# A graph layer's last gathers: SyncE fetches the rows of four columns, one row per transfer, with row numbers from registers

## Chip, cores and metric

The kernel runs on one core of a Trainium2 chip. The metric is the device time of one execution in microseconds (us); less is better. Engines are named as in the profile: PE is TensorE (PEld its weight loads), DVE is VectorE, ACT is ScalarE, POOL is GpSimd, SP is SyncE. A letter q behind an engine (POOLq, SPq, ACTq) stands for its instruction queue: register steps, waits and the issuing of DMAs.

## The reference

One relational graph layer with 3125 nodes of 128 features, 32 relations and 53125 edges. In short:

```python
h = relu(layernorm(x))
table = einsum('nd,rdo->rno', h, weight_relation)     # a row of 128 for each relation and node
msg = table[edge_type, node_of_edge] * edge_weight[:, None]
out = x + segment_sum(msg, target_of_edge, 3125) + h @ root
```

## The kernel before

The work has two stages. In the first, TensorE makes the table of all products (100 units of 128 nodes by 8 relations), ScalarE scales each unit into one of four staging buffers, and SyncE stores it in memory; meanwhile VectorE sorts the edges by target node into 416 columns of 128 edges (one edge per partition) and works out the number of the table row that each edge needs, `row_idx[128, 416]`.

In the second stage the columns are summed, one after another. For each column:

- GpSimd fetches the 128 rows of the column with one indirect DMA into a ring of 104 slots (`gather`, line 438; two columns make a batch, and the semaphores `gathered[0]` to `gathered[3]` take turns by batch);
- ScalarE weighs the rows by the edge weights, `m_hi` (`high`, line 583), after a wait for the column's batch;
- VectorE makes the rest of the product that `m_hi` rounds away, `m_lo` (`low`, line 1074);
- VectorE (three columns of four, `sel`, line 1086) or ScalarE (every fourth column, lines 594 and 597, two steps) makes the selection matrix that says which target node each edge goes to; it spans only the window of nodes that the column can hold, some 580 wide in the middle and under 400 for the last dozen columns;
- TensorE adds `m_hi` and `m_lo` times the selection to the sums (line 754).

A bank of sums that no later column touches is copied, turned and added to `x` (lines 1101, 765, 1107), and SyncE stores it to the output (lines 390 and 394).

GpSimd's order is written out by hand. It gathers the first 90 columns as soon as the first 28 units of the table are stored, if none of them needs a later unit; then it waits for the whole table (`table_stored`) and gathers the rest. The first lap around the ring (104 columns) is straight code; the three laps after it are a loop, `Fori(1, LAPS)` at line 476. Before a slot is filled again, `idx_ready` says that VectorE has used its old content and put in the new row numbers.

SyncE's queue, in order: the loads of the inputs, the 100 table stores (line 383), the output stores as their banks are ready, and at last waits for all stores.

`w_lo` holds the low part of the weights for the table; after the last unit nobody reads it. A branch decides by the data whether windows can be used; what is told above is the branch that runs here. The other one has loops over the columns, which the change alters as well, and isn't run.

Of the kernel before, what the change touches and what calls it, by code (L numbers as in the profile page):

```python
# [32 lines left out]
F32 = mybir.dt.float32  # L33
# [9 lines left out]
P = 128  # L43
# [35 lines left out]
STAGE = 4  # L79
# [36 lines left out]
MISS = 1e-6  # L116

# [39 lines left out]
def build(nc, x, src, dst, edge_type, edge_weight, w_rel, root, limits, out):  # L157

    table_rows = nc.dram_tensor("table", (GROUPS * P * RELS, FEAT), F32, kind="Internal").ap()
    first_rows = table_rows[0:FIRST_ROWS, :]  # L160
    window = windows()
# [31 lines left out]
    with ctx:  # L193
# [44 lines left out]

        act_sel = w_hi[:, 0:2 * WIDE].rearrange("p (s c) -> p s c", c=WIDE)
# [45 lines left out]
        used_by = [max([v for v in range(u) if set(banks_of[v]) & set(banks_of[u])], default=None) for u in range(UNITS)]  # L285

# [58 lines left out]
        out_ready = sem("out_ready")  # L345
        out_stored = sem("out_stored")
# [7 lines left out]
        @block.sync  # L354
        def _(sp):
            for i, a in enumerate((src, dst, edge_type)):
                sp.dma_start(e_int[0:WIDE_ROWS, i, :],
                             a[0:WIDE_ROWS * SLOTS].rearrange("(p c) -> p c", c=SLOTS)).then_inc(edges_in, 16)

            def load_x(k):  # L360
                sp.dma_start(x_sb[:, k * per:(k + 1) * per, :],
                             x[k * per * P:(k + 1) * per * P, :].rearrange("(g p) f -> p g f", p=P)).then_inc(x_in[k], 16)

            def load_w(q):
                t0, n = STEPS[q]
                sp.dma_start(w_raw[:, t0 * FEAT:(t0 + n) * FEAT].rearrange("d (r o) -> d r o", o=FEAT),
                             w_rel[t0:t0 + n].rearrange("r d o -> d r o")).then_inc(w_in[q], 16)

            load_x(0)
            load_w(0)  # L370
            for k in range(1, X_PARTS):
                load_x(k)
            sp.wait_ge(pads_ready, 5)
            for a, b in ((0, WIDE_TAIL), (WIDE_TAIL, TAIL_NODES)):
                sp.dma_start(x_sb[a:b, FULL_GROUPS, :],
                             x[FULL_GROUPS * P + a:FULL_GROUPS * P + b, :]).then_inc(x_in[-1], 16)
            for q in range(1, len(STEPS)):
                load_w(q)


            for u, (t0, n, g) in enumerate(units):
                sp.wait_ge(prod_copied, u + 1)
                sp.dma_start(table_rows[u * UNIT_ROWS:(u + 1) * UNIT_ROWS, :].rearrange("(n r) f -> n (r f)", r=n),
                             stage[:, u % STAGE, 0:n * FEAT]).then_inc(stored[u % STAGE], 16)

            for k, b in enumerate(done):
                g = b * BANK // P
                sp.wait_ge(out_ready, k + 1)
                if g < FULL_GROUPS:
                    sp.dma_start(out[g * P:(g + 4) * P, :].rearrange("(g p) f -> p g f", p=P),  # L390
                                 x_sb[:, g:g + 4, :]).then_inc(out_stored, 16)
                else:
                    for a, e in ((0, WIDE_TAIL), (WIDE_TAIL, TAIL_NODES)):
                        sp.dma_start(out[g * P + a:g * P + e, :], x_sb[a:e, g, :]).then_inc(out_stored, 16)
            for s in range(STAGE):
                sp.wait_ge(stored[s], 16 * len(range(s, UNITS, STAGE)))
            sp.wait_ge(out_stored, 16 * (len(banks) + 1))

        @block.gpsimd
        def _(pool):  # L400
# [55 lines left out]
            def later_lap(lap, b, from_rows=table_rows):  # L456
                if b % WAVES == 0:
                    pool.wait_ge(idx_ready, (lap - 1) * (RING // BODY) + b // WAVES + 2)
                pool.wait_ge(gathered[b % WAVES], lap * (16 * BATCH * PER_LAP // WAVES) + 16 * BATCH * (b // WAVES))
# [16 lines left out]
            with pool.Fori(1, LAPS) as lap:  # L476
                for b in range(PER_LAP):
                    later_lap(lap, b)

        @block.scalar  # L480
        def _(act):
# [96 lines left out]
            def high(t, slot, u, first):  # L578
                if u % BATCH == 0:
                    act.wait_ge(gathered[u // BATCH], t * (16 * BATCH // BODY) + (16 * BATCH))  # L580
                if not (first and u < MRING):
                    act.wait_ge(col_summed, t + (u - MRING + 1))
                nc.scalar.activation(m_hi[:, u % MRING, :], ring[:, bass.ds((slot + u) * FEAT, FEAT)],  # L583
# [20 lines left out]
            with act.If(is_long > 0):  # L604
# [4 lines left out]
                for lap in range(LAPS):  # L609
                    with act.Fori(max(1, lap * LAP_BODIES), (lap + 1) * LAP_BODIES) as body:  # L610
                        for u in range(BODY):
                            high(body * BODY, (body - lap * LAP_BODIES) * BODY, u, False)
            with act.Else():
                def weigh(c):
                    t = c // BODY * BODY
                    high(t, t % RING, c % BODY, c < BODY)
# [195 lines left out]
        def _(dve):  # L812
# [257 lines left out]
            def low(t, slot, u):  # L1070
                dve.wait_ge(hi_ready, t + (u + 1))
                if u % BATCH == 0:
                    dve.wait_ge(gathered[u // BATCH], t * (16 * BATCH // BODY) + (16 * BATCH))
                nc.vector.scalar_tensor_tensor(  # L1074
                    m_lo[:, u % MRING, :], ring[:, bass.ds((slot + u) * FEAT, FEAT)],
# [37 lines left out]
            with dve.If(is_long > 0):  # L1113
                for lap in range(LAPS):
                    start = lap * LAP_BODIES

                    def long_body(body, first):
                        t, slot = body * BODY, (body - lap * LAP_BODIES) * BODY
                        for u in range(BODY):
                            low(t, slot, u)  # L1120
# [11 lines left out]
                    with dve.Fori(start, (lap + 1) * LAP_BODIES) as body:  # L1132
                        long_body(body, False)

# [4 lines left out]
            with dve.Else():  # L1139
                copied = turned_out = 0  # L1140
                for c, (lo, hi) in enumerate(window):
# [5 lines left out]
                    low(c // BODY * BODY, c // BODY * BODY % RING, c % BODY)  # L1147
# [33 lines left out]
```

## Time and profile before

| | us |
|---|---|
| median of 3 runs | 634.21 |
| lowest and highest | 633.91, 635.82 |
| profiled execution, its own time | 629.61 |
| its span | 627.7 |
| POOL busy in the span | 423.8 |
| DVE busy in the span | 541.8 |
| PE busy in the span | 568.1 |

The span is the time from the first to the last instruction of one profiled execution. All positions in the text are counted in us from the start of this span. In a group of instructions, "idle before" is the time in which the engine had nothing to do just before them, with what ended it.

### The profile page before, as it was taken

The numbers are of one execution on the slowest core, as the hardware profiler recorded it, in microseconds if no ns is written. First come the engines' busy times: TensorE is split into PE (matmuls) and PEld (weight loads), VectorE is DVE, ScalarE is ACT, GpSimd is POOL, SyncE is SP. The second block draws the span as 40 slices with busy tenths as digits, with TensorE's granted clock in tenths as the row PEclk, the third lists the DMA queues.
The fourth block names the chain that finished last, engine by engine and source line by source line (L and its number), as shares of the span: only waits on it lengthen the run. The fifth ranks groups of instructions, "written<-read, shape, count | busy, mean of one in ns | idle before, by whom it ended". The sixth has DMA issues, their size and how long they took to land.

```text
span 627.7 us, 9242 instructions
## 1 busy us (share of the span) xinstructions
PE 568.1 (91%) x2782; PEld 451.3 (72%) x2782; DVE 541.8 (86%) x1187; ACT 435.9 (69%) x765; POOL 423.8 (68%) x433
## 2 busy tenths in 40 slices
PE   3999999999996999999999999998988999778974
PEld 2777667788664778887888877777777777667842
DVE  5989997998803999999999999999999999666663
ACT  2687777666775876777767888878788787555542
POOL 3300077777776777777777777777777777777772
PEclk9999999999996999999999999999999999765565
DMA  9667899999995212212121222121122221222221
GB/s 236 206 262 290 353 347 367 353 335 350 379 389 190 52 50 53 54 47 52 50 52 51 52 52 55 52 70 49 52 70 53 68 51 51 67 55 51 54 67 43
DMA packets 39159, 86.77 MB, mean 138 GB/s; under 512 B 8634, under 2 KB 19240, under 8 KB 39108
## 3 DMA queue, kind: packets, MB, share of 16 engines
q1 hardware_dynamic: 25332, 58.32, 24.3%
q0 software_dynamic: 13312, 27.29, 17.0%
q10 hardware_dynamic: 464, 0.54, 0.4%
q8 instruction: 24, 0.39, 0.3%
q14 instruction: 27, 0.22, 0.1%
HBM read 32.09 MB, written 54.03 MB: 137 GB/s over the span
## 4 chain that ended last, share of the span: by engine, by line
POOL 27%; issue 27%; PE 23%; DMA 16%; DVE 3%; ACT 2%; POOLq 1%; ACTq 0%
POOL ring L438 27%; DMA ring<-table,ring_idx 12%; PE psum L706 7%; PE psum L708 6%; PE psum L707 6%; DMA table<-stage 4%; ACT stage L562 2%; PE psum L661 1%; DVE sel L1086 1%; DMA ring<-in_edge_type 1%; PE psum L670 1%; DVE m_lo L1074 1%; PE psum L723 0%; PE psum L722 0%; PE psum L721 0%
## 5 line engine op out<-in xcount | busy, mean ns | idle before, releaser
L438 POOL DMA_INDIRECT ring<-table,ring_idx x416 | 412.8, 992 | 169.9 <-issue 116.1
L1086 DVE TENSOR_SCALAR sel<-iota,src_abs 128x582 fp32r<-128x582 uint16 (+38 forms) x312 | 292.7, 938 | 5.1 <-issue 4.7
L754 PE MATMUL psum<-sel,m_hi 128*128 128x512 f32 (+45 forms) x733 | 198.2, 365 | 36.4 <-DVE m_lo L1074 30.6
L754 PEld LDWEIGHTS psum<-sel,m_hi 128*128 128x128 f32 x733 | 120.0, 202 | 92.8 <-DVE m_lo L1074 84.1
L754 PE MATMUL psum<-sel,m_lo 128*128 128x512 f32 (+45 forms) x733 | 179.2, 339 | 0.0
L1074 DVE SCALAR_TENSOR_TENSOR m_lo<-ring,wgt,m_hi 128x128 fp32r<-128x128 f32 x416 | 133.3, 339 | 52.4 <-ACT m_hi L583 32.3
L583 ACT ACTIVATE m_hi<-ring,wgt 128x128 fp32r<-128x128 f32 x416 | 135.6, 388 | 49.4 <-DMA ring<-table,ring_idx 43.5
L562 ACT ACTIVATE stage<-psum,rstd 128x1024 f32<-128x1024 f32 x100 | 111.4, 1117 | 48.4 <-PE psum L708 40.1
L594 ACT ACTIVATE stage<-iota,src_abs 128x582 f32<-128x582 uint16 (+33 forms) x104 | 91.7, 881 | 70.0 <-PE psum L754 70.0
L754 PEld LDWEIGHTS psum<-sel,m_lo 128*128 128x128 f32 x733 | 128.0, 205 | 8.6
L597 ACT ACTIVATE w_hi<-stage,one 128x582 fp32r<-128x582 f32 (+33 forms) x104 | 92.1, 885 | 3.4
L706 PE MATMUL psum<-w_hi,hT_hi 128*128 128x512 f32 x200 | 84.9, 425 | 3.1 <-ACT stage L562 2.8
L708 PE MATMUL psum<-w_hi,hT_lo 128*128 128x512 f32 x200 | 78.7, 393 | 0.0
L707 PE MATMUL psum<-w_lo,hT_hi 128*128 128x512 f32 x200 | 78.3, 392 | 0.0
L754 PE MATMUL psum<-w_hi,m_hi 128*128 128x512 f32 (+47 forms) x245 | 60.2, 340 | 0.0
L754 PE MATMUL psum<-w_hi,m_lo 128*128 128x512 f32 (+47 forms) x245 | 59.8, 338 | 0.0
L706 PEld LDWEIGHTS psum<-w_hi,hT_hi 128*128 128x128 f32 x200 | 37.5, 188 | 26.4 <-issue 20.5
L754 PEld LDWEIGHTS psum<-w_hi,m_lo 128*128 128x128 f32 x245 | 42.6, 205 | 2.8
L754 PEld LDWEIGHTS psum<-w_hi,m_hi 128*128 128x128 f32 x245 | 42.3, 204 | 3.3 <-issue 0.4
L708 PEld LDWEIGHTS psum<-w_hi,hT_lo 128*128 128x128 f32 x200 | 37.5, 188 | 8.6
L707 PEld LDWEIGHTS psum<-w_lo,hT_hi 128*128 128x128 f32 x200 | 37.7, 189 | 6.2 <-issue 1.2
L1056 DVE COPY_PREDICATED wgt<-ring,wgt 128x208 f32<-128x208 uint8 (+1 forms) x42 | 20.4, 487 | 1.4
(111 smaller groups left out, 277.2 us busy)
## 6 DMA issues: line engine op xcount, KB each, us to landing
table<-stage SPq DMA_DIRECT2D x100, 512.0 KB, 4.2
ring<-table,ring_idx POOLq DMA_INDIRECT x416
ring<-in_L_gnn_weight_relation SPq DMA_DIRECT2D x4, 512.0 KB, 6.9
x_sb<-in_x SPq DMA_DIRECT2D x3, 512.0 KB, 8.2
out<-x_sb SPq DMA_DIRECT2D x6, 256.0 KB
limit<-limits ACTq DMA_DIRECT2D x1, 208.0 KB, 7.0
ring<-in_src SPq DMA_DIRECT2D x1, 192.0 KB
ring<-in_dst SPq DMA_DIRECT2D x1, 192.0 KB
```

What stands on the lines that cost most here:

```text
L438: nc.gpsimd.indirect_dma_start(out=rows[:, s, :], out_offset=None, in_=from_rows, in_offset=bass.IndirectOffsetOnAxis(ap=ring_idx[:, s:s + ...
L562: nc.scalar.activation(stage[:, u % STAGE, 0:n * FEAT], prod_of(u), ACT.Copy, scale=rstd[:, g:g + 1]).then_inc(prod_copied, 1)
L583: nc.scalar.activation(m_hi[:, u % MRING, :], ring[:, bass.ds((slot + u) * FEAT, FEAT)], ACT.Copy, scale=wgt[:, bass.ds(t + u, 1)]).then_i ...
L594: nc.scalar.activation(dist[:, 0:hi - lo], iota[:, 0, lo:hi], ACT.Square, scale=-1.0, bias=src_abs[:, c:c + 1]).then_inc(dist_ready, 1)
L597: nc.scalar.activation(act_sel[:, n % 2, 0:hi - lo], dist[:, 0:hi - lo], ACT.Relu, scale=-1.0, bias=one[:]).then_inc(act_sel_ready, 1)
L706: nc.tensor.matmul(bank, hT_hi[:, nodes], w_hi[:, cols], start=True, stop=False)
L707: nc.tensor.matmul(bank, hT_hi[:, nodes], w_lo[:, cols], start=False, stop=False)
L708: last = nc.tensor.matmul(bank, hT_lo[:, nodes], w_hi[:, cols], start=False, stop=True)
L754: last = nc.tensor.matmul(acc[:, a:e], part[:, c % MRING, :], chosen[:, a - lo:e - lo], start=False, stop=False, skip_group_check=True)
L1056: nc.vector.copy_predicated(wa, sw, wb).then_inc(replay_step, 1)
L1074: nc.vector.scalar_tensor_tensor(m_lo[:, u % MRING, :], ring[:, bass.ds((slot + u) * FEAT, FEAT)], wgt[:, bass.ds(t + u, 1)], m_hi[:, u % ...
L1086: return nc.vector.tensor_scalar(sel[:, slot, 0:hi - lo].rearrange("p (t c) -> p t c", c=third), some, src_abs[:, c:c + 1], None, ALU.is_e ...
```

## The change

SyncE gets a new block between the last table store and the first output store. It writes the row numbers of columns 404 to 407 from `row_idx` to memory (128 partitions of four numbers), waits until all table stores have landed, reads the 512 numbers back as one line of one partition (`sp_idx`, in `w_lo`), and then, in groups of 16, loads them into its registers and issues one DMA for each: one row of 512 bytes from the table to its place in `late_rows` (also in `w_lo`). Each of the 512 DMAs adds to one semaphore, `late_rows_in`.

GpSimd leaves out the two batches of these columns, and the last lap becomes straight code. The counts that `gathered` is waited for fall by what was left out (`fewer`). ScalarE's `high` and VectorE's `low` read columns 404 to 407 from `late_rows`, after a wait for all 512 rows. The waits for the table stores move from the end of SyncE's queue to the new block.

```diff
--- before.py
+++ after.py
@@ -114,6 +114,11 @@
+LATE_COLS = range(404, 408)
+SP_COLS = len(LATE_COLS)
+LOADS = 16
+STATIC_BODIES = (COLS - LATE_COLS.start // BODY * BODY) // BODY
+assert SP_COLS % BATCH == 0 and LATE_COLS.start % BATCH == 0 and COLS - LATE_COLS.start < RING
@@ -158,6 +163,7 @@
+    late_idx = nc.dram_tensor("late_idx", (P, SP_COLS), U32, kind="Internal").ap()
@@ -236,6 +242,8 @@
+        late_rows = w_lo[:, 0:SP_COLS * FEAT].bitcast(F32).rearrange("p (s f) -> p s f", f=FEAT)
+        sp_idx = w_lo[0:1, SP_COLS * FEAT:SP_COLS * (FEAT + P)].bitcast(U32)
@@ -283,6 +291,12 @@
+
+        def late_of(c):
+            return late_rows[:, c - LATE_COLS.start, :] if c in LATE_COLS else None
+
+        def fewer(c):
+            return 16 * len([b for b in LATE_COLS if b < c // BATCH * BATCH and b // BATCH % WAVES == c // BATCH % WAVES])
@@ -343,6 +357,9 @@
+        late_idx_out = sem("late_idx_out")
+        late_idx_in = sem("late_idx_in")
+        late_rows_in = sem("late_rows_in")
@@ -383,6 +400,21 @@
+            sp.wait_ge(decode, 1)
+            sp.dma_start(late_idx, row_idx[:, LATE_COLS.start:LATE_COLS.stop]).then_inc(late_idx_out, 16)
+            for s in range(STAGE):
+                sp.wait_ge(stored[s], 16 * len(range(s, UNITS, STAGE)))
+            sp.wait_ge(late_idx_out, 16)
+            sp.dma_start(sp_idx, late_idx.rearrange("p s -> (p s)").rearrange("(o c) -> o c", o=1)).then_inc(late_idx_in, 16)
+            sp.wait_ge(late_idx_in, 16)
+            for r0 in range(0, P * SP_COLS, LOADS):
+                _, found = nc.values_load_multi_w_load_instructions(
+                    sp_idx[0:1, r0:r0 + LOADS], [mybir.EngineType.SP], min_val=0, max_val=GROUPS * P * RELS - 1,
+                    skip_runtime_bounds_check_because="a row of the table by its making: type below 32, node below 3125")
+                for r, row in enumerate(found, r0):
+                    sp.dma_start(late_rows[r // SP_COLS:r // SP_COLS + 1, r % SP_COLS, :],
+                                 table_rows[bass.ds(row, 1), :]).then_inc(late_rows_in, 16)
+
@@ -392,8 +424,6 @@
-            for s in range(STAGE):
-                sp.wait_ge(stored[s], 16 * len(range(s, UNITS, STAGE)))
@@ -456,7 +486,8 @@
-                pool.wait_ge(gathered[b % WAVES], lap * (16 * BATCH * PER_LAP // WAVES) + 16 * BATCH * (b // WAVES))
+                pool.wait_ge(gathered[b % WAVES], lap * (16 * BATCH * PER_LAP // WAVES) + 16 * BATCH * (b // WAVES)
+                             - (fewer(lap * RING + b * BATCH) if lap is LAPS - 1 else 0))
@@ -473,9 +504,12 @@
-            with pool.Fori(1, LAPS) as lap:
+            with pool.Fori(1, LAPS - 1) as lap:
+            for b in range(PER_LAP):
+                if (LAPS - 1) * RING + b * BATCH not in LATE_COLS:
+                    later_lap(LAPS - 1, b)
@@ -575,12 +609,15 @@
-            def high(t, slot, u, first):
-                if u % BATCH == 0:
-                    act.wait_ge(gathered[u // BATCH], t * (16 * BATCH // BODY) + (16 * BATCH))
+            def high(t, slot, u, first, rows_of=None, less=0):
+                if rows_of is not None:
+                    act.wait_ge(late_rows_in, 16 * P * SP_COLS)
+                elif u % BATCH == 0:
+                    act.wait_ge(gathered[u // BATCH], t * (16 * BATCH // BODY) + (16 * BATCH - less))
-                nc.scalar.activation(m_hi[:, u % MRING, :], ring[:, bass.ds((slot + u) * FEAT, FEAT)],
+                nc.scalar.activation(m_hi[:, u % MRING, :],
+                                     ring[:, bass.ds((slot + u) * FEAT, FEAT)] if rows_of is None else rows_of,
@@ -607,13 +644,15 @@
-                    with act.Fori(max(1, lap * LAP_BODIES), (lap + 1) * LAP_BODIES) as body:
+                    with act.Fori(max(1, lap * LAP_BODIES), (lap + 1) * LAP_BODIES - lap // (LAPS - 1) * STATIC_BODIES) as body:
+                for c in range(COLS - STATIC_BODIES * BODY, COLS):
+                    high(c // BODY * BODY, c // BODY * BODY % RING, c % BODY, False, late_of(c), fewer(c))
-                    high(t, t % RING, c % BODY, c < BODY)
+                    high(t, t % RING, c % BODY, c < BODY, late_of(c), fewer(c))
@@ -1067,12 +1106,14 @@
-            def low(t, slot, u):
+            def low(t, slot, u, rows_of=None, less=0):
-                if u % BATCH == 0:
-                    dve.wait_ge(gathered[u // BATCH], t * (16 * BATCH // BODY) + (16 * BATCH))
+                if rows_of is not None:
+                    dve.wait_ge(late_rows_in, 16 * P * SP_COLS)
+                elif u % BATCH == 0:
+                    dve.wait_ge(gathered[u // BATCH], t * (16 * BATCH // BODY) + (16 * BATCH - less))
-                    m_lo[:, u % MRING, :], ring[:, bass.ds((slot + u) * FEAT, FEAT)],
+                    m_lo[:, u % MRING, :], ring[:, bass.ds((slot + u) * FEAT, FEAT)] if rows_of is None else rows_of,
@@ -1114,10 +1155,10 @@
-                    def long_body(body, first):
+                    def long_body(body, first, late=False):
-                            low(t, slot, u)
+                            low(t, slot, u, *((late_of(t + u), fewer(t + u)) if late else ()))
@@ -1129,8 +1170,11 @@
-                    with dve.Fori(start, (lap + 1) * LAP_BODIES) as body:
+                    with dve.Fori(start, (lap + 1) * LAP_BODIES - lap // (LAPS - 1) * STATIC_BODIES) as body:
+                    if lap == LAPS - 1:
+                        for body in range(COLS // BODY - STATIC_BODIES, COLS // BODY):
+                            long_body(body, False, True)
@@ -1144,7 +1188,7 @@
-                    low(c // BODY * BODY, c // BODY * BODY % RING, c % BODY)
+                    low(c // BODY * BODY, c // BODY * BODY % RING, c % BODY, late_of(c), fewer(c))
```

## Rows read from the trace of the kernel before

**Rows 1.** Costliest groups: line, engine, operation, count | busy, mean ns | idle before, releaser

```profile
L438 POOL DMA_INDIRECT ring<-table,ring_idx x416 | 412.8, 992 | 169.9 <-issue 116.1
```

**Rows 2.** Chain that ended last, by engine, share of the span

```profile
POOL 27%; issue 27%; PE 23%; DMA 16%; DVE 3%; ACT 2%; POOLq 1%; ACTq 0%
```

**Rows 3.** Busy time by stretch: start:end, length, engines' busy (instructions), clock, DMA share, GB/s

```profile
core 0: us, PE busy (x) PEld busy (x) DVE busy (x) ACT busy (x) POOL busy (x), PEclk, DMA share, GB/s
173.00:193.00 20.00, 17.05 (x69) 11.80 (x67) 0.81 (x1) 13.39 (x12) 15.10 (x16) 1.00 1.00 388
200.00:340.00 140.00, 136.61 (x709) 114.16 (x709) 140.00 (x204) 101.81 (x163) 107.41 (x107) 0.99 0.20 51
531.00:600.00 69.00, 59.48 (x220) 48.69 (x218) 46.70 (x103) 37.64 (x84) 52.35 (x55) 0.63 0.22 57
610.00:622.30 12.30, 7.70 (x20) 5.08 (x20) 5.67 (x17) 4.63 (x12) 5.87 (x7) 0.50 0.19 39
```

**Rows 4.** Waits from 531 us on: engine, line, awaited: total us, times, longest

```profile
ACT m_hi L583 <- DMA ring<-table,ring_idx: 43.2, 35, 2.4
...
POOL ring L438 <- issue: 19.5, 64, 0.3
```

**Rows 5.** Timeline of the end: start, duration, engine, line, what [idle before]

```profile
602.99 0.94 POOL L438 DMA_INDIRECT ring<-table,ring_idx  x1 [0.30 <-issue]
...
603.81 1.13 ACT L583 ACTIVATE m_hi<-ring,wgt 128x128 fp32r<-128x128 f32 x3
...
605.56 0.60 DVE L1086 TENSOR_SCALAR sel<-iota,src_abs 128x384 fp32r<-128x384 uint16 x1
...
606.76 0.40 ACT L583 ACTIVATE m_hi<-ring,wgt 128x128 fp32r<-128x128 f32 x1 [1.83 <-DMA ring<-table,ring_idx]
...
607.07 0.57 ACT L594 ACTIVATE stage<-iota,src_abs 128x354 f32<-128x354 uint16 x1
...
607.68 0.59 ACT L597 ACTIVATE w_hi<-stage,one 128x354 fp32r<-128x354 f32 x1
...
608.01 0.94 POOL L438 DMA_INDIRECT ring<-table,ring_idx  x1 [0.30 <-issue]
...
609.70 0.64 DVE L1074 SCALAR_TENSOR_TENSOR m_lo<-ring,wgt,m_hi 128x128 fp32r<-128x128 f32 x2 [0.25 <-ACT m_hi L583]
...
616.76 0.94 POOL L438 DMA_INDIRECT ring<-table,ring_idx  x1 [0.30 <-issue]
...
618.70 0.47 DVE L1086 TENSOR_SCALAR sel<-iota,src_abs 128x252 fp32r<-128x252 uint16 x1
...
620.20 0.69 ACT L583 ACTIVATE m_hi<-ring,wgt 128x128 fp32r<-128x128 f32 x2 [1.80 <-DMA ring<-table,ring_idx]
...
621.83 0.42 PE L754 MATMUL psum<-w_hi,m_lo 128*128 128x228 f32 x1
...
624.90 0.37 SPq L390 DMA_DIRECT2D out<-x_sb  x1
```

**Rows 6.** DMA issues on SyncE and ScalarE: by line (min/median/max ns), or by time

```profile
L394 SPq DMA_DIRECT2D out<-x_sb x2: 326/332/337, 374.1 to 374.5; - x2
...
374.09 0.70 SPq L394 DMA_DIRECT2D out<-x_sb  x2
...
2.12 0.43 SPq L361 DMA_DIRECT2D x_sb<-in_x  x1
...
L486 ACTq DMA_DIRECT2D ring<-in_src x1: 237/237/237, 2.2 to 2.2; - x1
```

**Rows 7.** Register steps by line: operation, count: min/median/max ns, first and last start

```profile
L603 ACTq TENSOR_LOAD <-long_i x1: 1122/1122/1122, 189.8 to 189.8; - x1
...
L423 POOLq TENSOR_LOAD <-late_i x1: 501/501/501, 35.0 to 35.0; - x1
...
L1112 DVEq FUSED_REGOPS  x1: 212/212/212, 172.5 to 172.5; - x1
...
L476 POOLq FUSED_REGOPS  x3: 53/53/64, 206.3 to 478.0; - x3
```

**Rows 8.** Chain of waits around the last table store: start, duration, what

```profile
190.83 5.77 DMA table<-stage
```

## The prediction

> **What bounds the kernel now.** I read the page's list of groups first, then the chain of waits, then the busy times by stretch, and last the timeline of the final 25 us. The costliest group is GpSimd's indirect gather, one per column of 128 rows: 416 of them, 412.8 us busy, and 169.9 us of idle time in front of them of which 116.1 us is "issue", which means that GpSimd waited for nothing [rows 1]. The chain that ended last lies for the most part in these gathers, the issue time between them and their landing [rows 2]. In the timeline each gather is busy 0.94 us and the next one begins 1.25 us after it, as those at 608.01 and 616.76 us show, seven gathers apart: 8.75 / 7 = 1.25 us [rows 5].
>
> Whether this pace sets the end depends on the stretch. From 200 to 340 us VectorE is busy in 140.00 of 140 us; the consumers are the limit there and live on the 90 columns that were gathered beside the table stores [rows 3]. From 531 us on VectorE is busy in 46.70 of 69 us, and GpSimd has 55 gathers in those 69 us, again 1.25 us each [rows 3]. From there ScalarE's weighing waits for the gather 35 times, 43.2 us in all, and GpSimd for nothing but its own issue in 64 of its gathers [rows 4]. So the last 70 columns run at GpSimd's pace, and each gather that GpSimd needn't make is worth 1.25 us there, if its column comes from elsewhere in time and the consumers can follow.
>
> **Part 1: four gathers fewer.** Counted back from the last gather (column 415 at 616.76), column 404 begins at 602.99 and column 408 at 608.01 [rows 5]. After the change 408 takes the place of 404. All that follows on GpSimd moves forward by 608.01 - 602.99 = 5.0 us. The last lap as straight code instead of a loop's third turn I cost at nothing: the first lap is straight code already and between 173 and 193 us it made 16 gathers in 20 us, 1.25 us each [rows 3]; a turn of the loop adds a register step of 0.05 us that falls into the gap between two gathers [rows 7].
>
> Can the consumers follow? After 403 they get 404 to 407 at once, and eight columns at GpSimd's pace. ScalarE needs for twelve columns 12 x 0.35 (0.69 for two) and three pairs of selection steps of 0.57 + 0.59: 4.2 + 3.5 = 7.7 us. VectorE needs 12 x 0.32 and nine selections of 0.60 falling to 0.47, say 0.54: 3.8 + 4.9 = 8.7 us [rows 5]. TensorE was busy 7.70 us from 610 to 622.3, at a granted clock of 0.50, the lower level of 1.2 GHz, for the last ten columns or so [rows 3]. Moved forward, the last two columns are weighed at 620.20 - 5.0 = 615.2 us; column 403 is weighed by 604.94 [rows 5], so there are 10.3 us, and all three need less. So the cover holds, and the whole 5.0 us comes through. If the matmuls of a column could not overlap at all, TensorE alone would keep back up to 1 us; the gain's lower end is 4.0.
>
> What stands behind the last matmul stays: 621.83 + 0.42 to the end of the span, 5.4 us with the last output store at 624.90 [rows 5].
>
> **Part 2: 512 rows through SyncE.** SyncE's queue has nothing to do between the last table store and the output stores, so the rows take no engine's time that counts. They have a time limit instead. ScalarE's and VectorE's first step for column 404 waits for all 512 rows; behind that wait stand on both engines all of columns 404 to 415, and TensorE behind them.
>
> Start: the last table store is on its way from 190.83 for 5.77 us, to 196.6 us [rows 8]. SyncE now waits there for the stores, which it did at the very end before. The row numbers' way out to memory is covered by these stores; the way back is one small transfer more, which I put at 2.5 us (a gather begun at 616.76 is used at 620.20, the 0.94 us of its own work included [rows 5]). The first register load follows, about 1 us. So the rows start at 200 us. Limit: 404's weighing was at 606.76; after the change the 5.0 us are kept whole if the twelve columns can be worked through without a gap up to the new end. With the first weighing (0.4), VectorE's 8.7 us less the first selection, which it makes ahead (0.6), the last column's matmuls (2.05 from 620.20 to 622.25, less the weighing and two of VectorE's steps of 0.32: 1.0) and the 5.4 us, a landing at T gives a span of T + 14.9. A span of 622.7 allows T = 607.8; the old span of 627.7 is passed at T = 612.8. With 2.5 us for the landing, the rows may take (607.8 - 2.5 - 200) / 512 = 0.79 us each; from 0.80 us each on the kernel is slower than before. **Everything hangs on SyncE's pace per row**, and its two unknown parts are an issue whose address comes from a register and a load of 16 registers.
>
> The issue: SyncE's plain stores of 48 and 5 rows took 0.33 us each, and 0.70 us for two, which leaves a gap of 0.04; ScalarE's one-row load took 0.237, SyncE's largest single issue that wasn't held up 0.43 [rows 6]. I take 0.33. The address: one fused register operation, 0.05 to 0.06 us where it recurs in GpSimd's loop, 0.21 at most after VectorE's load [rows 7]; I take 0.06 and a gap of 0.04. The load: one number took 0.50 us on GpSimd and 1.12 on ScalarE [rows 7]. Sixteen neighbouring numbers in one instruction cost between one such time (0.03 us a row) and sixteen (1.12 a row). I take one of 1.0 us, 0.06 a row, as it is one instruction and the time of one looks like a fixed trip. Sum: 0.33 + 0.04 + 0.06 + 0.04 + 0.06 = 0.53 us a row, 512 x 0.53 = 271 us, the rows are there at about 474 us, 134 us early. Lower bound: 0.237 + 0.04 + 0.05 + 0.04 + 0.03 = 0.40, 404 us. Upper bound: 0.43 + 0.04 + 0.21 + 0.04 + 1.12 = 1.84, 1144 us. With everything but the load at my values (0.47), a register may cost up to 0.32 us before the limit is missed.
>
> Here the Trainium skill speaks against the change. Its page "Runtime: NRT & Kernel Launch", section "Instruction fetch mechanics", puts a register load at about 200 ns per register, even in bulk. No row here loads more than one. By it the estimate would be 0.47 + 0.20 = 0.67 us a row and the rows there at 546 us, still in time; with the dearest issue and address of the rows, 0.72 + 0.20 = 0.92, they would be there at 674 and the kernel would take about 695 us.
>
> **Part 3: what moves on SyncE's queue.** The seven stores of finished outputs, the first at 374.09 us [rows 6], now stand behind the 512 rows. Nobody but SyncE's own last wait needs them; five or six come out in one go after the rows, at 0.33 to 0.4 us each, and the last one still waits for the last bank. At nothing while the rows are issued by 600 us; afterwards they would add their issue, some 2 us. The waits for the table stores leave the end, where they cost nothing.
>
> **Part 4: traffic.** 256 KB in small pieces join the gathers. From 173 to 193 us the DMA engines were busy at a share of 1.00 and 388 GB/s, and GpSimd still made a gather every 1.25 us; from 200 to 340, at a share of 0.20, it took 140 / 107 = 1.31 [rows 3]. So the gathers' pace doesn't follow the traffic. In the last stretch the rows are over.
>
> **The rivals.**
> (a) SyncE is too slow, and the kernel is slower than before. Place: the wait ahead of column 404. It decides from 0.80 us a row on. Price: if each register costs the 0.50 us of GpSimd's load, the pace is 0.47 + 0.50 = 0.97, the rows are there at 200 + 497 + 2.5 = 699, the span is 714 and the time 721 us. For it: four unknowns stand in one product with 512, and the dearest rows add up to more than twice the limit. Against it: it needs the load to cost per register, and then five times what I take.
> (b) The rows arrive, but the gain is kept back, by TensorE at its lower clock or by gathers that get slower. GpSimd waits for none of the consumers, so a delay of any gather lasts to the end. At my pace the rows run beside some 210 gathers; 0.024 us more for each and the 5.0 us are gone: about 634 us. For it: gathers were slower by 0.06 us where VectorE was full, so their pace isn't fixed [rows 3]. Against it: the stretch at a DMA share of 1.00.
> (c) The transfers don't overlap. The Trainium skill, page "DMA: Bandwidth & Descriptors", section "Anatomy of one DMA", gives a fixed cost of about 2 us per DMA for GpSimd's kind; one after another that would be an estimate of 1024 us for the rows. Here gathers begin 1.25 us apart and are used 3.8 us after they begin (602.99 and 606.76 [rows 5]), so transfers overlap; the chance of this is in (a).
>
> **How the numbers follow.** The profiled execution took 629.61 us with a span of 627.7; the median of the runs is 634.21. The 4.6 us between are outside what the change touches, so I take the 5.0 us from the median: 634.2 - 5.0 = 629.2 us. Chances: forecast 0.68 (628 to 630.5 us), (b) 0.11 (630.5 to 636), (a) with (c) 0.21, of which a few hundredths end below 637. The range is 627.8 to 637, which leaves out about 0.2. About 0.3% (1.9 us) is what a measurement can tell from no change; a gain of 2 to 4 us from (b) still counts as faster. That gives faster 0.73, same 0.06, slower 0.21.
>
> **What would show it.** Right: GpSimd's gathers stay 1.25 us apart with 412 of them, the last one begins near 611.8 us; SyncE's last row is issued before 605; ScalarE's weighing of 404 follows 403 without a wait; the output stores come in one bunch. Wrong: a long wait of ScalarE's m_hi or VectorE's m_lo for the rows ahead of column 404, with SyncE busy up to it; register loads of 16 that take more than 5 us; or a last gather at 611.8 us and an end later than 624.

## The result, and the profile after

| | before | after |
|---|---|---|
| median, us | 634.35 (633.91 to 635.82, 4 runs) | 627.50 (626.47 to 629.52, 4 runs) |
| ratio | | 0.989 (0.986 to 0.992) |
| profiled execution: time, span | 629.61, 627.7 | 627.55, 625.6 |

The kernel became 6.85 us faster, with the interval 5.0 to 8.8 us. The forecast was 5.0 us faster, 629.2 us, in a range from 627.8 to 637: the sign and the mechanism hold, and the time lies 0.3 us below the range. Two later series of twelve runs each gave ratios of 0.992 and 0.993 for the same changed kernel, with medians of 629.05 and 628.28 us (below), so the question of this study is why the range was drawn wrong, and whether the 1.9 us beyond four gathers belong to the change.

The costliest group after the change answers [rows 1]: four gathers fewer, nearly the same time for each (983 ns in the mean, 992 before).

```profile
L468 POOL DMA_INDIRECT ring<-table,ring_idx x412 | 405.1, 983 | 172.9 <-issue 114.1
```

SyncE's new work by line (operation, count: min/median/max ns, first and last start), then SyncE's issues by time (start, duration from the first to the end of the last):

```profile
L415 SPq FUSED_REGOPS  x512: 37/37/46, 203.6 to 456.8; - x171
L415 SPq MOVE w_lo<-table x512: 29/29/29, 203.7 to 456.9; - x171
L415 SPq DMA_DIRECT2D w_lo<-table x512: 224/225/314, 203.8 to 456.9; - x171
...
L411 SPq TENSOR_LOAD <-w_lo x32: 1135/1226/1385, 202.4 to 449.4; - x32
...
200.95 0.23 SPq L408 DMA_DIRECT2D w_lo<-late_idx  x1
203.77 253.39 SPq L415 DMA_DIRECT2D w_lo<-table  x512
457.22 0.69 SPq L426 DMA_DIRECT2D out<-x_sb  x2
```

The rows take 253.4 / 512 = 0.49 us each, and the last one is issued at 457.2 us, 150 us before it is wanted. The stores of finished outputs follow in one go.

The end of the timeline answers [rows 5]. At 607.58 ScalarE weighs column 404 from `w_lo`, directly behind column 403; nobody waits for the rows. Columns 405 to 407 follow at 608.98. The last gather begins at 614.79, where 611.8 was forecast: the whole table was ready 3.9 us later than in the first profile of before (below).

```profile
604.48 0.94 POOL L468 DMA_INDIRECT ring<-table,ring_idx  x1 [0.30 <-issue]
...
606.53 1.15 ACT L619 ACTIVATE m_hi<-ring,wgt 128x128 fp32r<-128x128 f32 x3
607.58 0.39 ACT L619 ACTIVATE m_hi<-w_lo,wgt 128x128 fp32r<-128x128 f32 x1
607.87 0.57 ACT L631 ACTIVATE stage<-iota,src_abs 128x354 f32<-128x354 uint16 x1
608.48 0.59 ACT L634 ACTIVATE w_hi<-stage,one 128x354 fp32r<-128x354 f32 x1
608.98 0.97 ACT L619 ACTIVATE m_hi<-w_lo,wgt 128x128 fp32r<-128x128 f32 x3
...
618.18 0.69 ACT L619 ACTIVATE m_hi<-ring,wgt 128x128 fp32r<-128x128 f32 x2 [1.52 <-DMA ring<-table,ring_idx]
...
622.87 0.37 SPq L422 DMA_DIRECT2D out<-x_sb  x1
```

**Two stages in one span.** The span is made of two stages, and the place to cut it is the first gather that waits for the whole table, column 90. The profile marks it by its releaser (in rows_unused, which waited only 0.74 us there, it is found as the 91st gather). Here is this gather in the first profile of the kernel before, then in the changed kernel's first profile, and below these the same and the last gather in the second profile of the kernel before (label b_again):

```profile
197.45 0.94 POOL L438 DMA_INDIRECT ring<-table,ring_idx  x1 [2.02 <-DMA table<-stage]
```

```profile
201.37 0.94 POOL L468 DMA_INDIRECT ring<-table,ring_idx  x1 [3.50 <-DMA table<-stage]
```

```profile
204.35 0.94 POOL L438 DMA_INDIRECT ring<-table,ring_idx  x1 [3.34 <-DMA table<-stage]
623.70 0.94 POOL L438 DMA_INDIRECT ring<-table,ring_idx  x1 [0.30 <-issue]
```

So the same program reaches it at 197.45 in one execution and at 204.35 in another, and from there the end of the span is 430.2 us away in both (627.7 - 197.45 and 634.6 - 204.35). In the changed kernel it is 424.2 (625.6 - 201.37). For all profiles of this study, in us (the first column from the span's start):

| kernel (label) | first gather after the table | from it to the last gather | of that, from column 388's gather on | last gather to the end | from the first to the end |
|---|---|---|---|---|---|
| before | 197.45 | 419.3 | 33.74 | 10.9 | 430.2 |
| before (b_again) | 204.35 | 419.4 | 33.74 | 10.9 | 430.2 |
| before_warm | 201.39 | 418.3 | 33.76 | 10.9 | 429.2 |
| rows_unused | 197.62 | 420.5 | 33.89 | 11.8 | 432.3 |
| after | 201.37 | 413.4 | 29.03 | 10.8 | 424.2 |
| after (a_again) | 201.22 | 415.6 | 29.09 | 10.8 | 426.3 |
| after (a_third) | 203.59 | 415.4 | 28.91 | 10.8 | 426.1 |
| skip_only | 204.49 | 414.6 | 29.14 | 10.9 | 425.5 |
| four_spaced | 204.63 | 413.7 | 29.21 | 10.8 | 424.4 |
| last_four | 203.35 | 415.2 | 28.84 | 11.8 | 427.0 |
| six_402 | 202.20 | 415.6 | 29.03 | 10.8 | 426.4 |
| six_spaced | 203.70 | 413.2 | 26.68 | 10.8 | 423.9 |
| loads2 | 204.80 | 414.3 | 28.72 | 20.5 | 434.8 |

The last column holds what the change can act on, and between the two profiles of before and the three of after it falls from 430.2 to a mean of 425.5: 4.7 us, where 5.0 were forecast. The first column is the length of the first stage, and it moves by seven microseconds in the same kernel.

The second stage scatters by some 2 us as well, and the fourth column shows where: not near the change. Here is column 388's gather, 27 gathers ahead of the last one in before and 23 in after:

```profile
583.02 0.94 POOL L438 DMA_INDIRECT ring<-table,ring_idx  x1 [0.30 <-issue]
```

```profile
585.76 0.94 POOL L468 DMA_INDIRECT ring<-table,ring_idx  x1 [0.30 <-issue]
```

Up to it the second stage takes 384.4 to 386.6 us, in kernels of either kind. From it to the last gather it takes 33.74 to 33.76 us in the three profiles of GpSimd's old order and 28.9 to 29.1 in the three of after. So the gathers end 4.7 us earlier, within 0.1 us: four at 1.25, less 0.2 to 0.3 us by which single steps of the changed last lap are longer than 1.25. Which steps these are differs from profile to profile, and their cause is open.

### The profile page after: what moved, and what is told of

Its sections match the earlier page's. It is cut to its first block and busy times, and to the rows that moved or that the text cites. A ratio compares the mean times of both kernels' runs of the same rounds, so it can differ in the third digit from the quotient of the medians.

```text
span 625.6 us, 10784 instructions
## 1 busy us (share of the span) xinstructions
PE 565.4 (90%) x2782; PEld 450.4 (72%) x2782; DVE 539.4 (86%) x1187; ACT 435.7 (70%) x765; POOL 416.0 (67%) x429
## 5 line engine op out<-in xcount | busy, mean ns | idle before, releaser
L468 POOL DMA_INDIRECT ring<-table,ring_idx x412 | 405.1, 983 | 172.9 <-issue 114.1
L793 PE MATMUL psum<-sel,m_hi 128*128 128x512 f32 (+45 forms) x733 | 195.6, 361 | 36.6 <-DVE m_lo L1115 30.6
L793 PE MATMUL psum<-sel,m_lo 128*128 128x512 f32 (+45 forms) x733 | 177.4, 336 | 0.0
L1115 DVE SCALAR_TENSOR_TENSOR m_lo<-ring,wgt,m_hi 128x128 fp32r<-128x128 f32 x412 | 131.7, 338 | 48.6 <-ACT m_hi L619 48.6
L619 ACT ACTIVATE m_hi<-ring,wgt 128x128 fp32r<-128x128 f32 x412 | 134.0, 388 | 43.4 <-DMA ring<-table,ring_idx 37.5
L793 PEld LDWEIGHTS psum<-sel,m_lo 128*128 128x128 f32 x733 | 126.5, 203 | 8.6
L1095 DVE COPY_PREDICATED wgt<-ring,wgt 128x208 f32<-128x208 uint8 (+1 forms) x42 | 20.5, 487 | 1.4
```

The lines of the kernel that those rows point to most:

```text
L468: nc.gpsimd.indirect_dma_start(out=rows[:, s, :], out_offset=None, in_=from_rows, in_offset=bass.IndirectOffsetOnAxis(ap=ring_idx[:, s:s + ...
L793: last = nc.tensor.matmul(acc[:, a:e], part[:, c % MRING, :], chosen[:, a - lo:e - lo], start=False, stop=False, skip_group_check=True)
L1095: nc.vector.copy_predicated(wa, sw, wb).then_inc(replay_step, 1)
L1115: nc.vector.scalar_tensor_tensor(m_lo[:, u % MRING, :], ring[:, bass.ds((slot + u) * FEAT, FEAT)] if rows_of is None else rows_of, wgt[:, ...
```

## The experiments

**The same two kernels again.** No edit. The first question was how much of the 6.85 us is chance.

> The kernel before, once more, for a second profile of it. Theory A (the change is worth four gathers; the rest of the measured 6.9 us is how executions differ ahead of column 90): the first gather after the wait for the whole table begins somewhere between 197 and 203 us, differs from the first profile's 197.45 by some us, and the span differs by the same; from that gather to the end of the span it takes 430 us as before (within 1 us). Theory B (the change itself quickens the second stage by more than four gathers): the time from that gather to the end is 430 here too, but 424 or less in every kernel with the change.

Measured: 631.34 us in ten runs (629.05 to 637.0), ratio to the kernel before, that is to itself, 0.997 (0.993 to 1.001). The first gather after the table lies 6.9 us later than in the first profile and the span is 6.9 us longer; the rest is the same to 0.1 us. Theory A holds, though it gave the place as at most 203 us.

> The changed kernel, once more. Theory A: 629 us or less, with a ratio to before between 0.988 and 0.993; from the first gather after the wait for the table to the end of the span 424 to 425.2 us. Theory B: 424 or less, ratio 0.989 or below.

Measured: ratio 0.9915 (0.988 to 0.995), median 629.05 us; 426.3 us from the first gather after the table to the end. The ratio fits theory A and makes 5.4 us; the second stage came out 1.1 us longer than A allowed and 2.3 us above B's bound. Theory B, a second stage of 424 or less in every changed kernel, falls.

> The changed kernel beside the other two, for the ratio on the same chip. Theory A: ratio to before 0.990 to 0.994, from the first gather after the table to the end 424 to 426.5 us.

Measured: ratio 0.993 (0.991 to 0.996), median 628.28 us, 426.1 us. As A has it.

**The four gathers alone.**

```diff
-            sp.wait_ge(decode, 1)
-            sp.dma_start(late_idx, row_idx[:, LATE_COLS.start:LATE_COLS.stop]).then_inc(late_idx_out, 16)
...
-                    act.wait_ge(late_rows_in, 16 * P * SP_COLS)
+                    pass
...
-                    dve.wait_ge(late_rows_in, 16 * P * SP_COLS)
+                    pass
```

> GpSimd leaves out the four columns, SyncE fetches nothing for them, and the consumers weigh what stands in the w_lo buffer: the rows of 512 edges are left out of the result. Theory A: the four gathers are the whole gain; the time is that of the changed kernel within 1 us, as SyncE's rows cost nobody anything. Theory C (the small transfers slow the gathers beside them): 1 to 3 us below the changed kernel. Theory B', that the straight last lap or the shorter loop gives part of the gain, isn't told apart here.

SyncE's block is left out, the consumers weigh what stands in the buffer, and the waits for the table stores are back at the end of SyncE's queue.

Measured: 425.5 us from the first gather after the table to the end, in the middle of the changed kernel's three, and 29.1 us from column 388's gather to the last, as there. The time, 631.56 us and a ratio of 0.996 (0.992 to 1.000), is not the changed kernel's within 1 us: its median lies 2.5 us above that of a_again, measured beside it. The forecast for the time is missed. The intervals overlap, the fastest runs of both lie at 624.2 and 624.6 us, and the profiled execution began its second stage at 204.49, among the latest in the table, so I put the 2.5 us down to the first stage; this is not shown. That the rows slow the gathers (theory C) would have made it faster than the changed kernel, and nothing here points that way.

**The rows alone.** SyncE fetches the 512 rows, but everybody uses the ring, and GpSimd gathers all 416 columns with its last lap as straight code.

```diff
-            return late_rows[:, c - LATE_COLS.start, :] if c in LATE_COLS else None
+            return None
...
-                if (LAPS - 1) * RING + b * BATCH not in LATE_COLS:
-                    later_lap(LAPS - 1, b)
+                later_lap(LAPS - 1, b)
...
+            sp.wait_ge(late_rows_in, 16 * P * SP_COLS)
```

> SyncE fetches the 512 rows as in the changed kernel, but nobody reads them: GpSimd gathers all 416 columns (its last lap as straight code) and the consumers use these. Theory A: no difference to the kernel before, within 1 us; SyncE's rows are through at 457 us and the gathers beside them keep their pace. Theory C: slower by 1 to 3 us, with a longer mean step of the gathers between 204 and 457 us. Theory B (straight last lap, or something else than the four gathers, brings 1.9 us): faster than before by about 2 us.

Measured: ratio 1.000 (0.996 to 1.003). The execution profiled began its second stage at 197.62, next to 197.45 in the first profile of before, so the two can be laid side by side over the 253 us in which the rows run. First before, then rows_unused, each from 204 to 457 us (busy time of each engine, granted clock, DMA share, GB/s):

```profile
204.00:457.00 253.00, 242.09 (x1327) 201.09 (x1325) 251.87 (x466) 194.00 (x369) 193.78 (x195) 1.00 0.21 53
```

```profile
204.00:457.00 253.00, 242.33 (x1327) 201.39 (x1326) 251.89 (x466) 194.06 (x369) 193.86 (x195) 1.00 0.21 54
```

195 gathers in both, 193.78 and 193.86 us busy. The second stage of this profile is 2.1 us longer than in the first profile of before. 1.0 us of that lies ahead of column 388, where it takes 386.6 us and the changed kernel, with the same rows beside the gathers, 384.4 to 386.5; 0.15 us lies from there to the last gather. So neither the 512 small transfers nor the straight last lap has a cost or a gain that can be told from the scatter. The prediction's rival (b), so far as it rested on slower gathers, falls. The tail, 11.8 us instead of 10.9, shows 0.15 us more from the last gather to the last weighing and the rest mostly between the last store's issue and the end; that was not followed up.

**SyncE made slower.**

```diff
-LOADS = 16
+LOADS = 2
```

> The changed kernel with two register loads per instruction instead of 16 (256 loads instead of 32). A row's steps without its load took 0.41 us and a load of 16 took 1.23 us in the profile of after. If a load costs per instruction, about 1.0 us, a row needs 0.41 + 0.5 = 0.93 us with its gaps: the last row lands at 204 + 476 + 2.5 = 683 us, ScalarE waits for the rows ahead of column 404, and by T + 14.9 the span is 698 us: rival (a) of the prediction as it would look. If a load costs per register (1.23 / 16 = 0.08 each), the pace is 0.5 us, the rows are through before 460 us and the time is that of the changed kernel.

Measured: 640.0 us in two runs, ratio 1.012 (1.005 to 1.019); the second stage takes 434.8 us, 4.6 more than in before. A load of two registers takes 0.73 us, so neither of the two assumptions was right, and the pace is 418.70 / 512 = 0.82 us a row, a little over the 0.80 from which the prediction said the kernel is slower than before. The load by line; SyncE's issues by time; ScalarE's end:

```profile
L411 SPq TENSOR_LOAD <-w_lo x256: 642/734/881, 205.7 to 623.7; - x128
...
206.54 418.70 SPq L415 DMA_DIRECT2D w_lo<-table  x512
625.30 0.69 SPq L426 DMA_DIRECT2D out<-x_sb  x2
...
611.63 0.69 ACT L619 ACTIVATE m_hi<-ring,wgt 128x128 fp32r<-128x128 f32 x2 [0.63 <-DMA ring<-table,ring_idx]
626.23 0.40 ACT L619 ACTIVATE m_hi<-w_lo,wgt 128x128 fp32r<-128x128 f32 x1 [13.90 <-DMA w_lo<-table]
```

This is rival (a) as it looks: one wait of 13.90 us ahead of column 404, with SyncE issuing rows up to it, and the output stores behind. The rows are used 1.0 us after the last issue ended (625.24, by the row above the stores' 625.30), where I had put 2.5 for the landing; from 626.23 to the end of the span it takes 13.4 us, where I had 14.9. A loss at 0.82 us a row fits the 0.80 that was worked out; where it begins between 0.49 and 0.82 was not measured.

**Without the cover.**

```diff
-LATE_COLS = range(404, 408)
+LATE_COLS = range(412, 416)
```

> SyncE fetches columns 412 to 415 instead of 404 to 407. GpSimd's last gather (411) begins as early as 411's place in the row allows, 5.0 us before column 415's in the kernel before. Theory A (the cover: behind the four free columns GpSimd needs 10 us for eight more, in which the consumers catch up): without it the consumers do four columns after the last gather has landed, which costs 2.1 to 2.4 us; from the first gather after the table to the end of the span 427.3 to 428 us, against 430.2 in the kernel before and 424.2 to 426.3 in the changed one. If the consumers are far faster than worked out, as good as the changed kernel.

Measured: ratio 0.9945 (0.991 to 0.998), 427.0 us from the first gather after the table to the end, against 425.5 in the mean of the changed kernel's profiles and a forecast of 427.3 to 428. ScalarE at the end of it:

```profile
621.08 0.69 ACT L619 ACTIVATE m_hi<-ring,wgt 128x128 fp32r<-128x128 f32 x2 [0.72 <-DMA ring<-table,ring_idx]
621.68 0.39 ACT L619 ACTIVATE m_hi<-w_lo,wgt 128x128 fp32r<-128x128 f32 x1
621.97 0.47 ACT L631 ACTIVATE stage<-iota,src_abs 128x228 f32<-128x228 uint16 x1
622.48 0.49 ACT L634 ACTIVATE w_hi<-stage,one 128x228 fp32r<-128x228 f32 x1
622.87 0.97 ACT L619 ACTIVATE m_hi<-w_lo,wgt 128x128 fp32r<-128x128 f32 x3
```

Columns 412 to 415 begin when 410 and 411 are weighed, and end at 623.84, 2.1 us after these: the price that was worked out. The span shows only half of it, since the last gather (618.59) was used 2.5 us after it began and not 3.4 as column 415's in the kernel before [rows 5]; why, the profile doesn't say. The tail is 11.8 us instead of 10.8, so the place of the free columns is worth about 1 us in this profile; the times (0.9945 beside 0.9915 and 0.993) can't tell.

**Six columns.**

```diff
-LATE_COLS = range(404, 408)
+LATE_COLS = range(402, 408)
-LOADS = 16
+LOADS = 32
```

> Six columns (402 to 407), 32 registers per load. SyncE's 768 rows at 0.41 + 1.3/32 = 0.45 us each are through at 204 + 348 = 552 us. Theory A (1.25 us per gather left out): 7.5 us less than the kernel before, if the consumers follow; VectorE needs 14 columns x 0.72 = 10.1 us where 8.9 are left, so some 1 us may be kept back: from the first gather after the table to the end 422.7 to 424 us. If the gain of the change comes from elsewhere (theory B), about the time of the changed kernel.

Measured: ratio 0.993 (0.990 to 0.996), 426.4 us, where 422.7 to 424 were forecast: no gain over four columns. It isn't the consumers. GpSimd's gathers around the gap:

```profile
603.77 0.94 POOL L468 DMA_INDIRECT ring<-table,ring_idx  x1 [0.30 <-issue]
605.02 0.94 POOL L468 DMA_INDIRECT ring<-table,ring_idx  x1 [0.30 <-issue]
608.85 0.95 POOL L468 DMA_INDIRECT ring<-table,ring_idx  x1 [2.89 <-issue]
610.10 1.06 POOL L468 DMA_INDIRECT ring<-table,ring_idx  x1 [0.30 <-issue]
```

The gather of column 408 begins 3.83 us after that of 401 instead of 1.25. The page puts the 2.89 us down to "issue", since it knows of no releaser, but the code has one: a batch waits for the batch before it on the same of four semaphores, and with three of four batches left out that is the one just issued, which has to land first.

**Six columns with gaps.** To take the wait away, not its cover, the free batches are spread so that each batch's predecessor was issued three batches earlier.

```diff
-LATE_COLS = range(404, 408)
+LATE_COLS = [390, 391, 396, 397, 402, 403]
-LOADS = 16
+LOADS = 32
```

> Six columns again, but not side by side: 390, 391, 396, 397, 402 and 403, 32 registers per load. Theory E (what six neighbouring columns lost is a wait of GpSimd: a batch waits for the batch before it on the same of four semaphores, and with three of four batches left out that is the gather just issued): here each batch's predecessor was issued at least three batches earlier, GpSimd's steps stay at 1.25 us, and from the first gather after the table to the end of the span it takes 430.2 - 7.5 = 422.7 us, within 1 us. Rows through about 205 + 370 = 575 us, ahead of column 390 at some 590. If it is the consumers that kept the gain back, 424.5 to 426 us as with six neighbouring columns.

Measured: the 2.9 us are gone, 423.9 us from the first gather after the table to the end, 2.5 us less than with six neighbours and 1.2 above the forecast of 422.7 (over its bound by 0.2). That fits theory E. Two columns more should be worth 2.5 us, and from column 388's gather to the last 2.3 of them are there: 26.7 us against 28.9 to 29.1 in the changed kernel. What kept the second stage from the forecast lies ahead of column 388, where this execution took 386.5 us, as a_again and a_third did, and after 384.4. In the runs it is the changed kernel's equal, with a ratio of 0.993 (0.990 to 0.996) beside 0.993 for a_third in the same comparison; twelve runs that spread over six to seven us don't settle 2.3.

> Four columns, 398, 399, 404 and 405, 16 registers per load. Theory E: in the changed kernel the gathers behind the gap of two batches lost some 0.4 us by the same wait; here they don't, and from the first gather after the table to the end of the span it takes 424.5 to 425.2 us, where the changed kernel's two profiles have 424.2 and 426.3. Else the same as the changed kernel, no difference that can be measured either way.

```diff
-LATE_COLS = range(404, 408)
+LATE_COLS = [398, 399, 404, 405]
```

Measured: ratio 0.994 (0.992 to 0.997), 424.4 us. Not to be told from the changed kernel, as expected. But theory E's other half, that the changed kernel loses some 0.4 us by its two neighbouring batches, isn't borne out: from column 388's gather to the last it takes 29.2 us here and 28.9 to 29.1 there, and in a_third the gather of column 408 follows 403's after the usual 1.25 us.

**The first stage.** What moves the start of the second stage? The matmuls of the first stage look different in the two profiles of before: in the first one they take 0.39 us from 18.7 us on, in b_again 0.63 until 27.4 us. A matmul of the same size, before and then b_again:

```profile
18.73 0.40 PE L707 MATMUL psum<-w_lo,hT_hi 128*128 128x512 f32 x1
```

```profile
21.42 0.63 PE L707 MATMUL psum<-w_lo,hT_hi 128*128 128x512 f32 x1
```

So I kept TensorE busy from 2 us on, in the kernel before.

```diff
+            nc.vector.memset(heat[:], 1.0).then_inc(heat_ready, 1)
...
+            pe.wait_ge(heat_ready, 1)
+            for _ in range(16):
+                nc.tensor.matmul(psum[:, 7, 0:P], heat[:], heat[:], start=True, stop=True)
             pe.wait_ge(const_ready, 2)
```

> The kernel before with 16 matmuls of a constant tile on TensorE from about 2 us on, ahead of its twelve warm-up transposes. In six profiles the first gather after the table began at 197.5, 197.6, 201.2, 201.4, 204.4 and 204.5 us where TensorE's granted clock first stayed at its upper level from 12.6, 13.1, 22.2, 21.7, 28.0 and 29.8 us. Theory D (the spread between executions, and with it the part of the measured 6.9 us that four gathers don't explain, comes from when the clock rises in the first stage): with TensorE busy earlier the clock rises by 13 us or before in the profile, the first gather after the table begins at 197 to 198 us, the median falls by 2 to 4 us against the kernel before and the runs lie closer together. Otherwise the rise comes as late as before and the time is the same.

Measured: ratio 0.9995 (0.996 to 1.003), runs from 627.74 to 636.09 us. Busy times from 2 us on (columns as in [rows 3]):

```profile
2.00:9.00 7.00, 4.59 (x32) 4.40 (x31) 0.00 (x0) 1.49 (x2) 0.46 (x2) 1.00 0.97 268
9.00:18.00 9.00, 4.34 (x30) 3.28 (x28) 8.25 (x18) 3.49 (x6) 6.06 (x9) 0.99 1.09 280
18.00:28.00 10.00, 9.39 (x27) 7.16 (x27) 8.27 (x24) 2.88 (x5) 3.68 (x1) 0.50 0.29 92
28.00:60.00 32.00, 31.95 (x157) 24.37 (x156) 26.14 (x79) 25.27 (x39) 0.56 (x2) 1.00 0.60 242
```

By these rows the granted clock stood at its upper level (2.4 GHz) up to 18 us, while TensorE was busy for 4.34 of 9 us, then at 0.50, the lower one (1.2 GHz), from 18 to 28 us, and at 1.00 again after that. The test failed: the clock was up early, but it fell ahead of the first stage's early matmuls, and ten of them, from 20.88 to 26.85 us, still took 0.63 us. In the twelve other profiles the second stage begins the later, by and large, the more matmuls of this size took 0.63 us: none at 197.5 and 197.6, one or two at 201.4 and 201.2, five at 202.2 to 203.7, ten at 203.6 to 204.8. Here it began at 201.39 with ten, and the median, 632.17 us, lies 1.3 us under that of the kernel before beside it, where 2 to 4 were forecast. Nor do the rows of b_again put its slow matmuls beside the lower clock; they show 1.00:

```profile
18.00:28.00 10.00, 10.00 (x29) 7.70 (x30) 6.83 (x21) 2.73 (x5) 1.88 (x1) 1.00 0.25 83
```

What spreads the first stage over seven microseconds stays open; both kernels show it (197.45 to 204.35 before, 201.2 to 203.6 after).

## Why the prediction was right and wrong

**What bounds the end: right.** 412 gathers at the old pace, and the last one moves forward by what four cost. From the first gather after the table to the last gather it took 419.3 and 419.4 us before and 413.4 to 415.6 after. Forecast: 414.3. From column 388's gather on, where the scatter ahead is gone, the last gather comes 4.7 us sooner; the forecast was 5.0.

**The consumers follow: right.** Column 404 is weighed directly behind 403, and the end of the span comes 10.8 us after the last gather begins, as before.

**SyncE's pace: near, in part by luck, as errors cancel.** I had 0.53 us a row, it was 0.49. The issue with an address from a register took 0.225 us and not 0.33: ScalarE's one-row load, 0.237 [rows 6], was the nearer row. The address needed two register steps, 0.037 and 0.029, where I had one of 0.06. The gaps were larger: rows followed each other after 0.41 us between loads, of which these three steps are 0.29, and I had 0.08 for the gaps. The load of 16 registers took 1.23 us, where I took 1.0: nearer to one trip than to sixteen, with a small price for each register on top. (The lower bound of 404 us leaves out the 2.5 us of landing that the upper one has; nothing hangs on it.) The rule of the Trainium skill that I weighed against the change ("Runtime: NRT & Kernel Launch", section "Instruction fetch mechanics": some 200 ns per register even in bulk) doesn't hold for these loads from on-chip memory: 1.23 / 16 = 0.08 us each in the load of 16, and 0.73 / 2 = 0.37 in the load of 2 of loads2. The rows started at 203.8 us, 9.0 us after the last table store was issued; I had 9.2.

**Traffic and the moved stores: right.** Neither shows beyond the scatter, by rows_unused.

**The time: the step that failed is the one under "How the numbers follow"**, which took the 4.6 us between the profiled execution and the median as a fixed amount "outside what the change touches", put nothing into the range for the spread between executions, and so drew its lower end 1.4 us under the forecast. The place is right, as far as the profiles show: they differ by 7 us ahead of column 90 and by 2 us between there and column 388. But it is no fixed amount. An execution's own time is its span and 1.9 us (629.61 and 627.7 before, 627.55 and 625.6 after), so the runs of 634.2 us had spans of some 632: the profiled execution was simply a fast one of a kernel whose runs, as the later ones showed, reach from 628.1 to 640.4 us, with medians from 631.3 to 634.0 in series of 10 to 35 runs. A difference of 4.6 us between one execution and the median of three stood in the data that I had, and I spent it as a constant instead of reading it as the spread. The forecast itself was near: the changed kernel's later medians, 629.05 and 628.28, lie within 1 us of 629.2 and in the range.

The measured 6.85 us carry an interval of 5.0 to 8.8, with the forecast's 5.0 at its edge, but it comes from four runs on either side that lie within 1.9 and 3.1 us of each other, where twelve of the changed kernel spread over six to seven. With twelve runs the ratio makes the gain 5.4 us (0.9915) and 4.3 us (0.993 of 631.5), the medians 4.9 and 3.2, and the profiles' second stages give 4.7. The 1.9 us beyond four gathers are therefore not found in the kernel; that they are chance is what these runs say, not a cause that was shown.

**The rivals.** (a) exists and decides where it was put: at 0.82 us a row the kernel was 1.2% slower than before. (b) wasn't seen: the end comes 10.8 us after the last gather begins, as before, and the gathers keep their pace. (c) wasn't seen: the rows were issued some 0.41 us apart between loads, and in loads2 the last one was used 1.0 us after its issue, so they don't pile up.

## What to carry to other kernels

An engine that only waits can take over single pieces of work from the engine that sets the pace, even by a far dearer way (512 transfers instead of four), if the pieces are wanted late: work out its pace per piece, and the time limit, and leave some columns behind for the others to catch up in. Where work is left out of a chain whose waits take turns over a few semaphores, look at which predecessor each wait now means. And compare an execution's own time with the median before a forecast is tied to either: the difference is the spread, and the range needs it. Where executions scatter by more than the gain, measure it in the trace, from the last instruction that both kernels share ahead of the change.

## What the runs showed of the hardware

- A register load from on-chip memory took 0.73 us for 2 registers, 1.23 for 16 and 2.12 for 32 (medians of loads2, after and six_402): from 2 to 16 some 0.035 us for each register more, from 16 to 32 some 0.056.
- A row of 512 bytes with its address in a register was issued in 0.225 us on SyncE, less than the 48 and 5 rows of a plain store (0.33 [rows 6]).
- 512 such transfers beside the gathers left the gathers' pace as it was: 195 in 253 us with and without, 193.86 and 193.78 us busy.
